# A new order of the steps of all engines, and a low-rank product over 252 instead of 256 columns

**Profiler page.** The page is one execution under the profiler, slowest core; times in us unless marked ns, Lnnn a source line. Parts: engine busy times, 40 slices in busy tenths (PEclk is TensorE's granted clock), DMA queues, the critical chain, the costliest instruction groups (busy, mean ns, idle before and its releaser), DMA issues.

```text
span 158.1 us, 3079 instructions; the slowest of 8 cores (156.7 to 158.1 us)
## 1 busy us (share of the span) xinstructions
PE 149.0 (94%) x1032; PEld 126.8 (80%) x1032; DVE 102.1 (65%) x240; ACT 99.3 (63%) x179; POOL 109.1 (69%) x116
## 2 busy tenths in 40 slices
PE   6799999999989998999999999999999999999980
PEld 4478989998879787788888878888888877878970
DVE  1644799999999999968737541910205136865594
ACT  3687999899999999839847423906058442035211
POOL 7849999999988689586595870635957979235011
PEclk9999999999999999999999999999999999999997
DMA  5995064624824644691442272070068350000013
GB/s 128 154 317 215 0 263 141 193 79 147 202 82 155 166 137 130 137 359 45 182 132 86 93 207 102 0 265 4 0 234 271 100 192 4 0 0 0 0 34 102
DMA packets 6222, 19.99 MB, mean 126 GB/s; under 512 B 696, under 2 KB 1336, under 8 KB 6208
## 3 DMA queue, kind: packets, MB, share of 16 engines
q1 hardware_dynamic: 5904, 19.52, 40.0%
q10 hardware_dynamic: 304, 0.28, 0.6%
HBM read 19.27 MB, written 0.52 MB: 125 GB/s over the span
## 4 chain that ended last, share of the span: by engine, by line
PE 83%; DMA 5%; DVE 5%; POOL 2%; ACT 1%; issue 1%; SPq 1%; DVEq 0%; ACTq 0%
PE bank L981 29%; PE bank L1118 16%; PE bank L967 12%; PE bank L338 12%; DMA weights_raw<-w 5%; PE bank L1039 3%; PE bank L1079 3%; PE bank L1036 3%; PE bank L344 2%; PE bank L1048 1%; PE bank L1183 1%; POOL weights_hi_lo L452 1%; DVE stats_and_eps L794 1%; DVE x_normed L826 1%; ACT probs L578 1%
## 5 line engine op out<-in xcount | busy, mean ns | idle before, releaser
L452 POOL TENSOR_TENSOR weights_hi_lo<-weights_raw,weights_hi_lo 128x512 fp32r<-128x512 f32 x68 | 86.6, 1297 | 24.0 <-ACT weights_hi_lo L485 23.8
L981 PE MATMUL bank<-weights_hi_lo,xT_hi_lo 128*128 128x512 f32 x192 | 49.7, 400 | 0.0
L981 PEld LDWEIGHTS bank<-weights_hi_lo,xT_hi_lo 128*128 128x128 f32 x192 | 34.7, 188 | 7.6 <-ACT xT_hi_lo L523 0.6
L485 ACT ACTIVATE weights_hi_lo<-weights_raw 128x1024 fp32r<-128x1024 f32 (+1 forms) x32 | 30.7, 984 | 13.0 <-PE bank L1118 6.2
L1118 PE MATMUL bank<-weights_hi_lo,hT_hi_lo 128*128 128x512 f32 (+2 forms) x114 | 30.3, 401 | 0.0
L967 PE MATMUL bank<-weights_hi_lo,xT_hi_lo 128*128 128x256 f32 (+1 forms) x168 | 25.1, 285 | 0.7 <-ACT weights_hi_lo L485 0.4
L967 PEld LDWEIGHTS bank<-weights_hi_lo,xT_hi_lo 128*128 128x128 f32 x168 | 22.5, 189 | 2.1 <-issue 0.6
L1118 PEld LDWEIGHTS bank<-weights_hi_lo,hT_hi_lo 128*128 128x128 f32 (+2 forms) x114 | 20.5, 189 | 4.2 <-ACT hT_hi_lo L612 0.2
L873 DVE TENSOR_TENSOR hT_hi_lo<-bank,hT_hi_lo 128x512 fp32r<-128x512 f32 (+3 forms) x14 | 8.2, 593 | 18.4 <-ACT hT_hi_lo L612 17.9
L762 DVE TENSOR_TENSOR probs_lo<-bank,probs_hi 128x512 f16<-128x512 f32 x24 | 16.2, 684 | 0.2
L757 DVE TENSOR_REDUCE minus_max<-bank 128x2 fp32r<-128x512 f32 (+1 forms) x24 | 16.2, 684 | 0.3
(11 more groups left out here) (145 smaller groups left out, 224.3 us busy)
## 6 DMA issues: line engine op xcount, KB each, us to landing
weights_raw<-w SPq DMA_DIRECT2D x34, 512.0 KB, 4.3
late_rows<-rows SPq DMA_DIRECT2D x1, 512.0 KB, 7.3
x_and_constants<-first SPq DMA_DIRECT2D x1, 308.0 KB, 3.0
x<-x SPq DMA_DIRECT2D x1, 256.0 KB, 3.6
weights_raw<-w SPq DMA_DIRECT2D x1, 256.0 KB, 3.5
out<-x_normed SPq DMA_DIRECT2D x2, 128.0 KB, 1.8
out<-x_normed ACTq DMA_DIRECT2D x2, 128.0 KB, 1.8
local_point<-rows SPq DMA_DIRECT2D x1, 64.0 KB, 4.1
```

What stands on the lines that cost most here:

```text
L452: pool.tensor_tensor(lo, full, hi, ALU.subtract).then_inc(w_lo["pool"], 1)
L485: act.activation(hi, full, ACT.Copy).then_inc(w_hi["act"], 1)
L981: ins = pe.matmul(bank, xT[t][:, a, k * P:(k + 1) * P], weight(name, k, b), start=s == 0 and k == 0 and b == 0, stop=final and s == 3 and ...
```

**Starting point.**

| | before |
|---|---|
| time, median of 3 runs | 159.49 us (159.26 to 159.78) |
| time of the profiled execution | 159.79 us |
| its span on the slowest core | 158.1 us |
| spans of the 8 cores | 156.7 to 158.1 us |
| TensorE matmul busy | 149.0 us (94%), 1032 instructions |
| VectorE, ScalarE, GpSimd busy | 102.1, 99.3, 109.1 us (65%, 63%, 69%) |
| chain that ended last | TensorE 83%, DMA 5%, VectorE 5%, GpSimd 2%, ScalarE 1%, issue 1% |
| read from device memory | 19.27 MB, 125 GB/s over the span |

**Reference program.**

```python
x = x + _layernorm(_L0_attn_ref(_layernorm(x), w_qkv, b_qkv, w_dense, b_dense))
x = x + _layernorm(_L0_ffn_ref(_layernorm(x), base_W, gate_W, lora_A, lora_B))
x = x + _layernorm(_L1_attn_ref(_layernorm(x), up_w, gate_w, ..., ffn_gate_w, ffn_up_w, ffn_down_w))
x = x + _layernorm(_L1_ffn_ref(_layernorm(x), w12, b12, w3, b3))
...
# attention: 32 query heads and 8 key heads of 16, rotary embedding, causal softmax over 256 keys
# second block: base product plus rank-8 terms of the two best of 28 experts
logits = xf @ gate_W.T
h = jnp.einsum('nd,erd->ner', xf, lora_A) * (gate_full * SCALING)[:, :, None]
out = xf @ base_W.T + jnp.einsum('ner,eor->no', h, lora_B)
# third block: six powers of a gate (width 128) times an up product, plus a gated network of width 1248
approx_out = approx_out + (dterm * approx_up) @ fuse_weight[:, :, idx].T
ffn_out = jax.nn.silu(h @ ffn_gate_w.T) * (h @ ffn_up_w.T) @ ffn_down_w.T
# fourth block: a gated network of width 512 with biases
```

**Patch.** All five orders are replaced; every step is still there once and on the engine that had it, in another place of its engine's string. The second change is in `moeh`: it writes 252 columns, 224 + 28, where it wrote 256. The diff is cut to the beginning and the end of the orders.

```diff
@@ -75,70 +75,70 @@
 SP_ORDER = """
-x.0 x.1 w.0.0 w.1.0 w.2.0 w.3.0 w.4.0 w.6.0 w.5.0 w.8.0 w.7.0 w.10.0 w.11.0 w.9.0 w.12.0 w.15.0 w.14.0 lp.0 w.13.0
...
+x.0 x.1 w.0.0 w.1.0 w.2.0 w.3.0 w.4.0 lp.0 w.5.0 w.7.0 w.6.0 w.8.0 w.10.0 w.11.0 w.9.0 w.14.0 w.12.0 w.13.0 w.15.0
...
 """
 
 ACT_ORDER = """
-brow.0 const.0 bias.0 centre.0.0 norm.0 centre.1.0 table.0 xhi.0.0 norm.1 whi.0.1 xhi.1.0 const.1 whi.1.1 whi.1.2
-whi.2.1 qhi.0.0 khi.0 whi.2.2 whi.3.0 qkeep.0.0 kkeep.0 qhi.0.1 evac.0 khi.1 whi.4.0 qhi.1.0 qkeep.0.1 exp.0 exp.1
...
-whi.30.0 silu.0.2 whi.31.0 whi.29.0 hhi.0.5 whi.32.0 hhi.1.4 silu.1.2 whi.34.0 hhi.1.5 xhi.0.3 xhi.1.3 whi.33.0
-silu.0.3 silu.1.3 hhi.0.6 mean.0 hhi.1.6 mean.1 lastoff.0 out.0.1 lastoff.1 out.1.1
+brow.0 const.0 bias.0 centre.0.0 norm.0 centre.1.0 norm.1 xhi.0.0 whi.0.1 const.1 xhi.1.0 whi.1.1 whi.1.2 whi.2.2
+qhi.0.0 table.0 khi.0 whi.2.1 whi.3.0 qkeep.0.0 kkeep.0 qhi.0.1 qhi.1.0 whi.4.0 khi.1 evac.0 qkeep.0.1 exp.0 exp.1
...
+hhi.1.3 whi.31.0 whi.30.0 whi.32.0 hhi.0.5 silu.1.2 hhi.1.4 hhi.1.5 mean.0 xhi.0.3 whi.33.0 xhi.1.3 whi.34.0 silu.0.3
+hhi.0.6 silu.1.3 hhi.1.6 lastoff.0 out.0.1 mean.1 lastoff.1 out.1.1
 """
 
 DVE_ORDER = """
-fill.8 eps.0 stats.0 stats.1 bias.0 xlo.0.0 wlo.0.1 xlo.1.0 rope.0.0 qlo.0.0 klo.0 rope.1.0 rope.0.1 qlo.0.1 max.0
-max.1 rope.0.2 rope.1.1 max.2 qlo.0.2 max.3 plo.0 qlo.1.0 qlo.1.1 klo.1 plo.1 max.4 plo.2 max.5 ctx.0.0 plo.3 max.6
-max.7 plo.4 plo.5 ctx.0.1 max.8 ctx.0.2 max.9 plo.6 plo.7 max.10 ctx.0.3 plo.8 max.11 max.12 plo.9 clo.0 rope.1.2
...
-ubias.0 gbias.0 hmul.0.3 gbias.1 hlo.0.6 ubias.1 hmul.1.3 hlo.1.6 bstat.0.3 off.0.3 back.0.3 bstat.1.3 off.1.3
+eps.0 fill.8 stats.0 stats.1 bias.0 xlo.0.0 wlo.0.1 xlo.1.0 rope.0.0 qlo.0.0 klo.0 rope.1.0 rope.0.1 qlo.0.1 max.0
+max.1 klo.1 rope.0.2 qlo.1.0 rope.1.1 max.2 max.3 qlo.0.2 plo.0 plo.1 max.4 max.5 ctx.0.0 qlo.1.1 plo.2 max.6 max.7
+plo.3 plo.4 ctx.0.1 max.8 plo.5 max.9 plo.6 ctx.0.2 plo.7 max.10 ctx.0.3 plo.8 max.11 rope.1.2 clo.0 max.12 qlo.1.2
...
+ubias.0 gbias.0 hmul.0.3 gbias.1 ubias.1 hmul.1.3 hlo.0.6 hlo.1.6 bstat.0.3 off.0.3 back.0.3 bstat.1.3 off.1.3
 back.1.3
 """
 
 POOL_ORDER = """
-fill.3 fill.5 fill.0 ident.0 fill.4 fill.2 tri.0 fill.1 rsf.0.0 fill.6 rsf.1.0 whi.0.2 wlo.0.2 wlo.1.1 wlo.1.2 wlo.2.1
-wlo.2.2 wlo.3.2 vparts.0 wlo.4.1 wlo.4.2 whi.6.0 wlo.6.1 wlo.3.1 whi.5.0 wlo.6.2 wlo.5.1 fill.7 whi.7.0 whi.8.0
...
-rsb.1.2 rsf.0.3 wlo.33.1 rsf.1.3 wlo.33.2 rsb.0.3 rsb.1.3
+fill.3 fill.6 fill.5 fill.0 ident.0 fill.4 fill.2 orders.0 tri.0 rsf.0.0 fill.1 rsf.1.0 whi.0.2 wlo.0.2 wlo.1.1
+wlo.1.2 wlo.2.2 wlo.2.1 wlo.3.2 fill.7 wlo.3.1 wlo.4.1 whi.5.0 vparts.0 wlo.4.2 whi.7.0 whi.6.0 wlo.6.2 wlo.6.1
...
+wlo.33.1 wlo.33.2 rsf.1.3 rsf.0.3 wlo.34.2 wlo.34.1 rsb.0.3 rsb.1.3
 """
 
 PE_ORDER = """
...
-warm.15 warm.16 warm.17 warm.18 warm.19 lntr.1.0 heads.0.0 heads.0.1 heads.0.2 heads.1.0 heads.0.3 heads.0.4 heads.1.1
-heads.1.2 heads.0.5 qtr.0.0 ktr.0 heads.0.6 heads.0.7 heads.1.3 heads.0.8 scores.0 scores.1 heads.1.4 qtr.0.1 shift.0
-heads.1.5 shift.1 qtr.0.2 scores.2 probt.0 scores.3 shift.2 probt.1 qtr.0.3 shift.3 scores.4 probt.2 pv.0 ktr.1 pv.1
-scores.5 shift.4 probt.3 qtr.1.0 shift.5 scores.6 probt.4 scores.7 probt.5 pv.2 pv.3 shift.6 qtr.1.1 shift.7 pv.4
...
-lntr.0.3 d.1.6 d.1.8 u.0.12 u.0.13 u.0.14 g.0.12 g.0.13 u.0.15 lntr.1.3 g.0.14 g.0.15 g.1.12 g.1.13 g.1.14 g.1.15
-u.1.12 htr.0.3 u.1.13 u.1.14 u.1.15 d.0.9 d.0.10 htr.1.3 d.0.11 d.1.9 d.1.10 d.1.11
+warm.15 warm.16 lntr.1.0 warm.17 warm.18 warm.19 heads.0.0 heads.0.1 heads.0.2 heads.1.0 heads.1.1 heads.0.3 heads.0.4
+heads.1.2 heads.0.5 qtr.0.0 ktr.0 heads.1.3 heads.1.4 heads.0.6 heads.0.7 scores.0 scores.1 heads.0.8 qtr.0.1 shift.0
+heads.1.5 shift.1 qtr.0.2 probt.0 scores.2 scores.3 probt.1 shift.2 ktr.1 shift.3 qtr.0.3 scores.4 scores.5 pv.0 pv.1
+shift.4 probt.2 shift.5 probt.3 scores.6 qtr.1.0 scores.7 probt.4 qtr.1.1 pv.2 shift.6 shift.7 pv.3 probt.5 scores.8
...
+lntr.0.3 d.1.6 d.1.8 u.0.12 u.0.13 g.0.12 g.0.13 lntr.1.3 g.0.14 g.0.15 u.0.14 u.0.15 g.1.12 u.1.12 g.1.13 g.1.14
+u.1.13 htr.0.3 g.1.15 u.1.14 u.1.15 d.0.9 d.0.10 htr.1.3 d.0.11 d.1.9 d.1.10 d.1.11
 """
@@ -1094,7 +1094,7 @@
 
             def moeh(t, s):
                 pe.wait_ge(xlo_done[t], 2)
-                narrow(Tb[t][:, 0:256], t, "lora_a", PAIR["lora_a"], s, W_FIRST, moeh_done)
+                narrow(Tb[t][:, 0:LR + NE], t, "lora_a", PAIR["lora_a"], s, W_FIRST, moeh_done)
 
             def base(t, s):
                 pe.wait_ge((xhi_done if s < 2 else xlo_done)[t], 2)
```

More of the change, by code:

```diff
@@ L77 @@
 SP_ORDER = """
-x.0 x.1 w.0.0 w.1.0 w.2.0 w.3.0 w.4.0 w.6.0 w.5.0 w.8.0 w.7.0 w.10.0 w.11.0 w.9.0 w.12.0 w.15.0 w.14.0 lp.0 w.13.0
-w.16.0 w.17.0 w.18.0 late.0 w.19.0 w.20.0 w.22.0 w.21.0 w.24.0 w.26.0 w.25.0 w.23.0 w.27.0 w.28.0 w.30.0 w.31.0 w.29.0
-w.32.0 w.34.0 w.33.0 out.0.0 out.1.0
+x.0 x.1 w.0.0 w.1.0 w.2.0 w.3.0 w.4.0 lp.0 w.5.0 w.7.0 w.6.0 w.8.0 w.10.0 w.11.0 w.9.0 w.14.0 w.12.0 w.13.0 w.15.0
+w.17.0 w.16.0 late.0 w.18.0 w.19.0 w.21.0 w.20.0 w.22.0 w.23.0 w.24.0 w.25.0 w.28.0 w.26.0 w.27.0 w.31.0 w.29.0 w.30.0
@@ L81 @@
+w.32.0 w.33.0 w.34.0 out.0.0 out.1.0
 """
 ACT_ORDER = """
-brow.0 const.0 bias.0 centre.0.0 norm.0 centre.1.0 table.0 xhi.0.0 norm.1 whi.0.1 xhi.1.0 const.1 whi.1.1 whi.1.2
-whi.2.1 qhi.0.0 khi.0 whi.2.2 whi.3.0 qkeep.0.0 kkeep.0 qhi.0.1 evac.0 khi.1 whi.4.0 qhi.1.0 qkeep.0.1 exp.0 exp.1
-qkeep.0.2 qhi.0.2 qhi.1.1 phi.0 exp.2 phi.1 qkeep.0.3 exp.3 phi.2 kkeep.1 exp.4 phi.3 exp.5 qkeep.1.0 phi.4 phi.5
-exp.6 exp.7 qkeep.1.1 phi.6 exp.8 phi.7 whi.10.0 exp.9 phi.8 exp.10 phi.9 evac.1 chi.0 qkeep.1.2 phi.10 exp.11
@@ L88 @@
[L88 to L92, removed]
@@ L93 @@
-whi.30.0 silu.0.2 whi.31.0 whi.29.0 hhi.0.5 whi.32.0 hhi.1.4 silu.1.2 whi.34.0 hhi.1.5 xhi.0.3 xhi.1.3 whi.33.0
-silu.0.3 silu.1.3 hhi.0.6 mean.0 hhi.1.6 mean.1 lastoff.0 out.0.1 lastoff.1 out.1.1
+brow.0 const.0 bias.0 centre.0.0 norm.0 centre.1.0 norm.1 xhi.0.0 whi.0.1 const.1 xhi.1.0 whi.1.1 whi.1.2 whi.2.2
+qhi.0.0 table.0 khi.0 whi.2.1 whi.3.0 qkeep.0.0 kkeep.0 qhi.0.1 qhi.1.0 whi.4.0 khi.1 evac.0 qkeep.0.1 exp.0 exp.1
+qkeep.0.2 phi.0 qhi.0.2 qhi.1.1 phi.1 exp.2 exp.3 qkeep.0.3 kkeep.1 exp.4 phi.2 exp.5 orders.0 phi.3 phi.4 qkeep.1.0
@@ new lines @@
+exp.6 exp.7 phi.5 qkeep.1.1 phi.6 exp.8 exp.9 phi.7 whi.10.0 evac.1 phi.8 exp.10 qkeep.1.2 chi.0 phi.9 exp.11 qhi.1.2
+phi.10 exp.12 whi.11.0 qkeep.1.3 off.0.0 phi.11 exp.13 phi.12 xhi.0.1 square.0.1 exp.14 phi.13 exp.15 phi.14 whi.14.0
+exp.16 exp.17 rexp.0 whi.12.0 phi.15 exp.18 phi.16 hhi.0.0 exp.19 whi.13.0 whi.15.0 phi.17 exp.20 off.0.1 phi.18
+phi.19 exp.21 xhi.0.2 phi.20 exp.22 whi.17.0 phi.21 exp.23 phi.22 whi.16.0 phi.23 chi.1 silu.0.0 hhi.0.1 whi.18.0
+whi.20.0 off.1.0 square.1.1 xhi.1.1 whi.19.0 rexp.1 hhi.0.2 whi.21.0 hhi.1.0 whi.22.0 off.1.1 hhi.0.3 xhi.1.2 whi.23.0
@@ L95 @@
+whi.24.0 whi.25.0 silu.1.0 hhi.1.1 hhi.1.2 whi.26.0 silu.0.1 whi.27.0 silu.1.1 whi.28.0 whi.29.0 silu.0.2 hhi.0.4
+hhi.1.3 whi.31.0 whi.30.0 whi.32.0 hhi.0.5 silu.1.2 hhi.1.4 hhi.1.5 mean.0 xhi.0.3 whi.33.0 xhi.1.3 whi.34.0 silu.0.3
+hhi.0.6 silu.1.3 hhi.1.6 lastoff.0 out.0.1 mean.1 lastoff.1 out.1.1
 """
 DVE_ORDER = """
-fill.8 eps.0 stats.0 stats.1 bias.0 xlo.0.0 wlo.0.1 xlo.1.0 rope.0.0 qlo.0.0 klo.0 rope.1.0 rope.0.1 qlo.0.1 max.0
-max.1 rope.0.2 rope.1.1 max.2 qlo.0.2 max.3 plo.0 qlo.1.0 qlo.1.1 klo.1 plo.1 max.4 plo.2 max.5 ctx.0.0 plo.3 max.6
@@ L105 @@
-fstat.1.2 xlo.1.2 powers.1.0 powers.1.1 hlo.1.1 hmul.1.0 hmul.0.1 hlo.1.2 hlo.0.4 hlo.1.3 hmul.0.2 hmul.1.1 hlo.0.5
-hlo.1.4 bstat.0.2 off.0.2 hmul.1.2 back.0.2 hlo.1.5 xlo.0.3 bstat.1.2 off.1.2 back.1.2 fstat.1.3 fstat.0.3 xlo.1.3
-ubias.0 gbias.0 hmul.0.3 gbias.1 hlo.0.6 ubias.1 hmul.1.3 hlo.1.6 bstat.0.3 off.0.3 back.0.3 bstat.1.3 off.1.3
+eps.0 fill.8 stats.0 stats.1 bias.0 xlo.0.0 wlo.0.1 xlo.1.0 rope.0.0 qlo.0.0 klo.0 rope.1.0 rope.0.1 qlo.0.1 max.0
+max.1 klo.1 rope.0.2 qlo.1.0 rope.1.1 max.2 max.3 qlo.0.2 plo.0 plo.1 max.4 max.5 ctx.0.0 qlo.1.1 plo.2 max.6 max.7
@@ new lines @@
+plo.3 plo.4 ctx.0.1 max.8 plo.5 max.9 plo.6 ctx.0.2 plo.7 max.10 ctx.0.3 plo.8 max.11 rope.1.2 clo.0 max.12 qlo.1.2
+plo.9 plo.10 bstat.0.0 max.13 back.0.0 plo.11 max.14 max.15 plo.12 fvar.0.1 xlo.0.1 ctx.1.0 plo.13 max.16 max.17
+route.0.0 plo.14 max.18 route.0.1 max.19 plo.15 hlo.0.0 max.20 plo.16 bstat.0.1 plo.17 max.21 back.0.1 plo.18 plo.19
+max.22 xlo.0.2 max.23 plo.20 ctx.1.1 plo.21 fstat.0.2 plo.22 plo.23 ctx.1.2 ctx.1.3 powers.0.0 clo.1 powers.0.1
+bstat.1.0 hlo.0.1 back.1.0 hmul.0.0 fvar.1.1 xlo.1.1 route.1.0 route.1.1 hlo.0.2 hlo.1.0 bstat.1.1 back.1.1 xlo.1.2
@@ L108 @@
+fstat.1.2 powers.1.0 powers.1.1 hlo.1.1 hlo.1.2 hlo.0.3 hmul.1.0 hmul.0.1 hlo.1.3 hlo.0.4 hmul.1.1 hmul.0.2 hlo.0.5
+hmul.1.2 hlo.1.4 bstat.0.2 off.0.2 back.0.2 hlo.1.5 bstat.1.2 xlo.0.3 off.1.2 back.1.2 fstat.1.3 fstat.0.3 xlo.1.3
+ubias.0 gbias.0 hmul.0.3 gbias.1 ubias.1 hmul.1.3 hlo.0.6 hlo.1.6 bstat.0.3 off.0.3 back.0.3 bstat.1.3 off.1.3
 back.1.3
@@ L111 @@
 POOL_ORDER = """
```

(44 more changed lines are left out.)

**Effect.** About level: a run takes 0.47% less time than it did.

The changed kernel takes 158.44 us (median of 9 runs, 158.32 to 159.28) against 159.49 us before (9 runs, 159.17 to 160.09); the ratio is 0.9953 with a 95% interval of 0.9936 to 0.9970. It is faster by about half a per cent, 0.75 us by the ratio.

A forecast was written before the change was run, and what follows sets the result against it. The prediction took TensorE to bound most of the kernel. From 159.5 us it took about 0.5 us in attention and 0.1 us elsewhere, giving 158.9 us, between 157.7 and 160.2 us.

The forecast's parts named there:

- TensorE has no gaps behind attention: From about 63 to 149 us the chain runs almost wholly over TensorE; a new order gains only a few tenths.
- Some 0.5 us from attention: Attention, 20 to 63 us: of 3 to 4 us of chain not TensorE, a better order wins back perhaps 0.5 to 1 us.
- The start gives at most 0.3 us: First weight loads and their split keep dependences and load order, so no more than 0.3 us; the end likewise.
- 0.1 us for all but attention: Everything outside attention was counted in the sum as a gain of about 0.1 us.
- The way to a slower kernel: VectorE splits second tile's keys and queries before third and fourth row maxima, 0.7 to 1 us: 160.4 us; slower had chance 0.25.
- Four columns less in the low-rank product: Low-rank product: 4 columns fewer save about 0.001 us per matmul, some 0.03 us in 24 matmuls: nothing.

**Why the prediction was right, and where it was not.**

The forecast was 158.9 us, between 157.7 and 160.2, with "faster" the likeliest; measured were 158.44 us against 159.49 us, ratio 0.9953. The direction and the place were right, and the gain was larger than the 0.6 us forecast.

**The main cause.** TensorE bounds the kernel, and the new order makes it wait less in attention: from the first transpose of queries to the first dense product 23.12 instead of 23.43 us, from there to the transposes of unit 21 23.27 instead of 23.68 us, 0.72 us together (medians of the 8 cores). Of this 0.59 us is left when both tiles have left attention, and 0.09 us more is gained up to the end; 0.68 us is in line with the 0.75 us of the ratio (0.48 to 1.02 us by its interval). A smaller part comes from the start, 0.28 us on the earliest core. On the fastest core of an execution all of it, 0.96 us by these terms, is seen: 155.6 to 155.8 us in nine executions, against 156.5 to 156.7 us in 35 of the kernel before. What holds the gain is the order around the end of attention. There the new order has two narrow products of TensorE (the second and third part of the product tayin, about half a microsecond each) ahead of the last products with the probabilities and of the first up product. With these two alone put back behind them the two stretches there took 16.49 instead of 15.61 us, 0.88 us more, and the kernel took as long as the one before on the same chip, 160.91 against 160.94 us, ratio 1.0007 (0.9985 to 1.0030).

**TensorE has no gaps behind attention, so a new order can win only tenths there: right.** From about 77 us to the end the old order takes 79.28 us and the new one 79.19 us. But it can lose more than tenths there: the new order behind attention alone made the kernel slower, 159.90 against 159.35 us, ratio 1.0028, since TensorE then stood before the transposes of the powers, 0.80 us more in one stretch.

**Some 0.5 us from attention: the mechanism was right, the term somewhat too small.** It is 0.72 us in attention, 0.59 us net. The term came from 3 to 4 us of the chain that isn't TensorE (3.9 us by its rows between 20 and 63 us), cut by feel, so that it came so near the net is in part luck. The places that could have been priced are TensorE's idle times in the trace before, 0.60 us ahead of a score product that waits for an exponential and 0.26 and 0.18 us near unit 23; after, one of 0.21 and one of 0.09 us are left.

**The start gives at most 0.3 us: right as a bound, and hardly seen in the time.** The earliest core reaches the first transpose of queries at 14.77 us with the old start and at 14.49 us in the changed kernel, and the new start alone took the span of the fastest core from 156.6 to 156.2 us. But the slowest core is what counts, and the first weights land up to 2 us later on one core than on another (7.13 to 9.23 us in one trace). With the new start alone the kernel took 159.22 against 159.35 us, ratio 0.9989, interval 0.9969 to 1.0009. The forecast had 0.1 us for all but attention.

**The way to a slower kernel was the wrong one.** Splitting the second tile's keys and queries before the third and fourth row maxima was to push the softmax back; the stretch that holds them became 0.31 us shorter. The real danger, which the prediction did not see, lies where a lead is handed on. With the new order up to the end of attention and the old one behind, attention took 0.72 us less and the kernel took 159.40 against 159.35 us. What comes next then waits for weight splits, whose time ScalarE and GpSimd set, for the last rest of the probabilities, or for the powers. Each repair of one wait brought out the next: with weight pair 17 split in time the stretch to the products of the powers fell from 8.40 to 7.89 us and the one ahead of it rose from 8.04 to 8.20 us; with the two tayin steps forward as well these became 8.45 and 7.64 us.

**Four columns less in the low-rank product are worth nothing: right.** Alone it took 159.64 against 159.62 us, ratio 1.0003; twelve matmuls took 1.40 instead of 1.43 us, 0.06 us for all 24.

**What is left open.** Which single exchange of steps makes the 0.31 us and the 0.41 us in attention was not tried. The new order until the first dense product gives 0.18 of the 0.31 us, and keeps them to the end. In the second half the short stretch that ends with the wait of 0.60 us for an exponential became 0.78 us shorter (1.62 instead of 2.40 us), and later ones gave part of it back, 0.44 us in one ahead of the products of unit 17. The changed kernel was not run on the chip on which the two tayin steps were put back.

**What to carry to other kernels.**

Measure an order of steps by the start of the bounding engine's steps at places ahead of which both orders have done the same work, and take each core by itself before the median. Such stretches repeated within 0.1 us here, whole times did not within 1 us. Look at the fastest core of each execution too, since late loads can hide a gain on the slowest. When several engines are over 90% busy, a lead in one stretch can be worth nothing until the steps behind it are drawn up for it too: here the order up to the end of attention and the order behind it were worth nothing, or less, each by itself, and half a per cent together. Keep products whose inputs are long ready as filler for the places where the other engines deliver last.
